# Attention outputs evicted by ScalarE and added by GpSimd, statistics moved, two weights loaded in an earlier layer, fewer filler products

## The edit

In each attention layer, the output tiles of batches 0 to 5 are copied out of `misc` by ScalarE, with the bias, into `rfull`, and GpSimd adds them from there to `X`; batches 6 and 7 stay with VectorE. The load of the reciprocals into `rfull` waits for the additions. The statistics of batches 0 to 5 are taken two batches later, in steps 3 and 4; the moments that follow start in step 5 of the last batch. `wr` and `w1` of the last layer get SBUF of their own, and are loaded at the start of the second attention layer's last batch. The fillers behind the last step go from twelve to nine.

```diff
--- attention
+        BY_VECTOR = B - 2
...
             if name[0] == "o":
-                return x_set, 2 * b + int(name[1]) + 1
+                return x_set if b >= BY_VECTOR else o_set, 2 * b + int(name[1]) + 1
...  SyncE, load_reciprocals(b), before it fills rfull
                 if b >= 1:
                     sp.wait_ge(att_set, 2 * b)
+                    own(sp)
+                    sp.wait_ge(x_set, 2 * min(b, BY_VECTOR))
...  SyncE, body
+                    if (b, s) == (B - 1, 0) and collected:
+                        for name in ("wr", "w1"):
+                            sp.dma_start(mem[name][:], dram[name]).then_inc(mem["ahead_in"], 16)
...  TensorE, behind the last step
-                    keep_warm(st[:, 1, :], 12, N)
+                    keep_warm(st[:, 1, :], 9, N)
...  ScalarE, unit_out
+                elif b < BY_VECTOR:
+                    t = int(name[1])
+                    act.wait_ge(o_made, 2 * b + t + 1)
+                    nc.scalar.activation(rfull[:, t, :], misc[:], ACT.Identity, bias=bo_all[:, t:t + 1])\
+                      .then_inc(o_set, 1)
...  VectorE, unit_out
-                elif name[0] == "o":
+                elif name[0] == "o" and b >= BY_VECTOR:
...  VectorE, step
-                if b == B - 1 and s == 1:
+                if b == B - 1 and s == 5:
                     moments = moments_to_follow()
...
-                if b >= 1 and quad == O_QUAD and at == 2:
+                if b == B - 1 and quad == O_QUAD and at == 2:
                     moments_of(b - 1, 0)
-                if b >= 2 and s == 0:
-                    moments_of(b - 2, 1)
+                if b >= 2 and s in (3, 4):
+                    moments_of(b - 2, s - 3)
...  GpSimd, body
                 for s in range(STEPS):
+                    if s == 0 and b >= 2:
+                        add_outputs(b - 2, 1)
+                    if s == STEPS - 1 and 1 <= b <= BY_VECTOR:
+                        add_outputs(b - 1, 0)
...
+            def add_outputs(b, t):
+                pool.wait_ge(o_set, 2 * b + t + 1)
+                i = CT * b + t
+                pool.tensor_tensor(X[:, i, :], X[:, i, :], rfull[:, t, :], ALU.add).then_inc(x_set, 1)
--- routed_sum
-        w1, w3, w2 = (sb(n, [128, KT, N], F32) for n in ("w1", "w3", "w2"))
-        wr = sb("wr", [128, KT, R_N], F32)
+        w1, wr = mem["w1"], mem["wr"]
+        w3, w2 = (sb(n, [128, KT, N], F32) for n in ("w3", "w2"))
...  SyncE
-            for n, t, name in ((0, wr, "wr"), (0, w1, "w1"), (1, w3, "w3"), (1, w2, "w2")):
-                sp.dma_start(t[:], d[name]).then_inc(weights_in[n], 16)
+            for t, name in ((w3, "w3"), (w2, "w2")):
+                sp.dma_start(t[:], d[name]).then_inc(weights_in, 16)
...  TensorE
-                    pe.wait_ge(weights_in[1], 32)
+                    pe.wait_ge(weights_in, 32)
...
-            pe.wait_ge(weights_in[0], 32)
+            pe.wait_ge(mem["ahead_in"], 48)
--- program, between the mixture and the second attention layer
+        mem["w1"] = ctx.enter_context(nc.sbuf_tensor("w1", [128, KT, N], F32))
+        mem["wr"] = ctx.enter_context(nc.sbuf_tensor("wr", [128, KT, R_N], F32))
```

More of the change, by code:

```diff
@@ L314, in attention @@
         att_set = sem("att_set")
+        o_set = sem("o_set")
         x_set = sem("x_set")
@@ L523, in body @@
                     if (b, s) == (1, 0) and "gate_w" in dram:
-                        sp.dma_start(mem["gate_w"][:], dram["gate_w"]).then_inc(mem["gate_in"], 16)
+                        sp.dma_start(mem["gate_w"][:], dram["gate_w"]).then_inc(mem["ahead_in"], 16)
+                    if (b, s) == (B - 1, 0) and collected:
+                        for name in ("wr", "w1"):
+                            sp.dma_start(mem[name][:], dram[name]).then_inc(mem["ahead_in"], 16)
                     if s == 1 and b >= 1:
@@ L1296, in _ @@
                 if t == 0:
-                    pe.wait_ge(mem["gate_in"], 16)
+                    pe.wait_ge(mem["ahead_in"], 16)
                     logits_of(0)
@@ L1633, in routed_sum @@
         acc = pb("acc", [R_N, N], F32)
-        weights_in = [sem(f"weights_in{n}") for n in range(2)]
+        weights_in = sem("weights_in")
         xl_set, turned, xT_set = sem("xl_set"), sem("turned"), sem("xT_set")
@@ L1854, in program @@
         }
-        for name in ("passed", "moments_chain", "made", "gate_in"):
+        for name in ("passed", "moments_chain", "made", "ahead_in"):
             mem[name] = ctx.enter_context(nc.semaphore(name))
@@ L1864, in program @@
         mixture(nc, d, X, mem, norms["m0"])
-        attention(nc, "a1", layers[1], X, mem, 0.25, Collected(nc, ctx, X, mem), True, norms["a1"], norms["m1"])
+        mem["w1"] = ctx.enter_context(nc.sbuf_tensor("w1", [128, KT, N], F32))
+        mem["wr"] = ctx.enter_context(nc.sbuf_tensor("wr", [128, KT, R_N], F32))
+        attention(nc, "a1", layers[1] | {k: d[k] for k in ("w1", "wr")}, X, mem, 0.25, Collected(nc, ctx, X, mem), True, norms["a1"], norms["m1"])
         routed_sum(nc, d, X, mem, norms["m1"], out)
```

## The computation

```python
x = x + xattn0(layernorm(x), ctx)   # 16 heads of 16, with rotary embedding
x = x + moe(layernorm(x))           # 64 experts, top 6 of a softmax, plus a shared expert
x = x + xattn1(layernorm(x), ctx)   # 16 heads of 16
x = x + ffn2(layernorm(x))          # top 2 of 8 gates; h = silu(silu(x w1') w3') w2', summed by gate into 8 rows

def xattn(x, c):                    # Wo, bo are Wm, bm in layer 0
    q, k, v = (W @ y + b for each of Wq x, Wk c, Wv c)
    p = softmax(q k' * scale)       # per head, 512 x 512
    return Wo @ (p v) + bo
```

## Where the time went without the edit

| | |
|---|---|
| time, median of 3 | 1720.25 us |
| profiled execution, own time | 1720.74 us |
| its span | 1719.0 us, granted clock 0.983 |
| busy: TensorE, VectorE, ScalarE, GpSimd | 96%, 62%, 49%, 43% of the span |
| row maxima, VectorE, each layer | 512 of 0.68 us |
| output tile added by VectorE | 15 per layer recorded from `misc`, 0.74 us each |
| statistic of one finished tile, VectorE | 0.68 us |
| TensorE's waits for `misc` from VectorE, first layer | 2.2 us in 6 |
| granted clock 1547.5 to 1550.0, 1550.0 to 1554.3, 1554.3 to 1556.0, 1556.0 to 1562.0 us | 1.00, 0.87, 0.50, 0.66 |
| filler products behind the first layer's last step | 10.57 us from 514.22 us |

### Its profile

How to read it: one execution, slowest core, us unless ns; L and a number is a source line. 1 busy time by engine, 2 the same in 40 slices (tenths; PEclk the granted TensorE clock), 3 DMA queues, 4 the chain that set the end, 5 groups by cost and what they waited for, 6 DMA issues and landing times. The chain is left out here.

```text
span 1719.0 us, 30476 instructions
## 1 busy us (share of the span) xinstructions
PE 1652.4 (96%) x10568; PEld 790.0 (46%) x10568; DVE 1072.2 (62%) x2232; ACT 847.0 (49%) x1653; POOL 746.9 (43%) x669
## 2 busy tenths in 40 slices
PE   9899999999998999999999978899999999998998
PEld 5333333333334554788877843233332333336764
DVE  5987888788875773222222258687788787863221
ACT  1377777777673331222222210577766777653443
POOL 5847665756102776211111147867766643000000
PEclk9899999999999999999999988899999999999999
DMA  7544555355317301899999767889678835204000
GB/s 201 81 90 102 113 114 108 86 112 103 60 32 258 98 26 27 273 352 350 349 348 346 254 212 132 147 157 164 144 161 160 162 85 101 64 13 160 0 0 12
DMA packets 121229, 247.51 MB, mean 144 GB/s; under 512 B 24466, under 2 KB 25874, under 8 KB 120724
## 3 DMA queue, kind: packets, MB, share of 16 engines
q1 hardware_dynamic: 90804, 186.21, 40.6%
q0 software_dynamic: 20480, 42.04, 11.9%
q10 hardware_dynamic: 9824, 17.70, 2.9%
HBM read 153.05 MB, written 40.47 MB: 113 GB/s over the span
## 5 line engine op out<-in xcount | busy, mean ns | idle before, releaser
L855 DVE TENSOR_REDUCE a1mx<-a1sc 128x1 f32<-128x512 f32 x512 | 331.5, 683 | 87.1 <-PE a1sc L607 86.7
L855 DVE TENSOR_REDUCE a0mx<-a0sc 128x1 f32<-128x512 f32 x512 | 328.1, 684 | 76.0 <-PE a0sc L607 75.7
L794 ACT ACTIVATE a0probs<-a0st 128x512 f32<-128x512 f32 x512 | 277.7, 595 | 145.5 <-PE a0st L628 143.7
L794 ACT ACTIVATE a1probs<-a1st 128x512 f32<-128x512 f32 x512 | 277.7, 594 | 140.2 <-PE a1st L628 137.4
L1339 PEld LDWEIGHTS m0up<-m0gxT,m0w 128*128 128x128 f32 x1536 | 181.4, 192 | 31.6 <-issue 31.6
L1339 PE MATMUL m0up<-m0gxT,m0w 128*128 128x128 f32 x1536 | 182.0, 275 | 1.6 <-ACT m0gxT L1404 1.6
L1584 POOL DMA_INDIRECT m0gx<-token_rows,m0tokens x64 | 61.0, 954 | 238.3 <-PE m0tp L1318 227.7
L642 PE MATMUL a0o_ps<-a0probs,a0vz 128*32 128x512 f32 x1024 | 137.2, 608 | 0.2 <-ACT a0probs L794 0.2
L642 PE MATMUL a1o_ps<-a1probs,a1vz 128*32 128x512 f32 x1024 | 136.6, 605 | 0.2 <-ACT a1probs L794 0.2
L628 PE MATMUL a1st<-a1qst,a1kst 49*128 49x512 f32 x512 | 130.2, 502 | 4.9 <-DMA a1qst<-a1mrow 4.8
L138 POOL DMA_INDIRECT X<-expert_rows,index x72 | 112.9, 1568 | 49.7 <-DMA X<-expert_rows,index 34.1
(11 more groups left out here) (273 smaller groups left out, 2555.6 us busy)
## 6 DMA issues: line engine op xcount, KB each, us to landing
m0w<-in_gate_up SPq DMA_DIRECT2D x64, 768.0 KB, 6.2
m0w<-in_down SPq DMA_DIRECT2D x64, 256.0 KB, 6.8
expert_rows<-m0eo ACTq DMA_DIRECT2D x64, 256.0 KB, 7.3
a0kst<-a0halves SPq DMA_DIRECT2D x96, 128.0 KB, 4.5
a1kst<-a1halves SPq DMA_DIRECT2D x96, 128.0 KB
a0qst<-a0halves SPq DMA_DIRECT2D x93, 128.0 KB, 4.4
a1qst<-a1halves SPq DMA_DIRECT2D x93, 128.0 KB, 5.2
m0w<-in_down SPq DMA_DIRECT2D x64, 128.0 KB, 8.5
```

Of the source, the lines that this page charges most:

```text
L794: nc.scalar.activation(probs[g % PROBS][:, 2 * pair + e, :], st[:, n % BANKS, :], ACT.Exp, scale=scale).then_inc(exp_set, 1)
L855: dve.tensor_reduce(mx[q % 2][:, col:col + 1], sc[:, sc_use[gs, j] % BANKS, :], AX.X, ALU.max, negate=True).then_inc(max_set, 1)
```

## A guess before measuring

The prediction took TensorE to set the pace in both attention layers. Weights -6.3, fillers -5.3, and outputs less moved statistics -2.5 took 1720.25 us to 1706 us, range 1697 to 1714.

## Measured

The edit hardly moved the run time (-0.49%).

| | before | after |
|---|---|---|
| time, median of 7 | 1721.43 us (1717.31 to 1724.14) | 1712.82 us (1709.06 to 1715.06) |
| ratio | | 0.9951, 95% interval 0.9939 to 0.9963 |
| span of the profiled execution | 1719.0 us | 1712.6 us |

The change is worth 8.6 us, half a per cent, where 14 were forecast. The forecast's range holds the time, close to its upper end. The ratio lies at the edge of the case that the forecast held likeliest, faster by over 0.5%, and its interval reaches to both sides of that edge.

What follows compares the result with a forecast made beforehand.

Steps and rivals of the forecast that it cites:

- the case that the forecast held likeliest: Whole kernel: faster by over 0.5%, chance 0.81, against 0.15 for within 0.5% and 0.04 for slower by over 0.5%.
- The fillers: End of both attention layers: nine filler products instead of twelve, TensorE still finds its data; -5.3 us together.
- The weights loaded ahead: Start of last layer: the 3.8 us wait for `w1` goes and most of the clock's 2.7 us returns; -6.3 us together.
- without the gap I expect most of these 2.7 us back: Last layer's first tile: logits and products slowed by the granted clock at 0.50 regain most of 2.7 us.
- The outputs: Both attention layers: TensorE's waits of 2.2 and 2.3 us for VectorE to empty the bank go; nearly 4 us gained.
- GpSimd's additions: Attention layers: off the path, holding back only gathers issued far ahead; no cost counted.
- The statistics and moments: Steps 3 and 4, where VectorE also shuffles (first layer) or works through moments (second): 1.5 us given back.
- The prediction's strongest counter-case: Steps 3 and 4: 24 moved statistics each pass 0.68 us to TensorE, 16 us, ending at 1722 us; no separate chance.

## Review

### Why the prediction was right in its direction and too large in its size

The kernel got faster by 8.6 us, from 1721.4 to 1712.8, where 14 were forecast. In the two profiled executions three parts gained 13.7 us, and one part, the new places of the statistics and the moments, gave 5.1 back. A quad below is four of a batch's sixteen steps; its length is read from the intervals between ScalarE's copies of the weighed values, one per quad.

- **The fillers**, forecast at 5.3 us: right. The nine filler products end 2.6 us sooner in each attention layer, and the products behind them start at once. With twelve fillers again the kernel took 1717.0 us.
- **The weights loaded ahead**, forecast at 6.3 us, of which 2.5 were to be the clock's: the wait went, the clock did not come back. The step that failed was "without the gap I expect most of these 2.7 us back". With the weights in place TensorE still had almost nothing to do from 1545.0 to 1548.3 us (one transposition of 0.66 us), the granted clock fell to 0.5, and the first tile's products took 6.18 us where the second's took 3.82. From the last addition of the attention layer to the end of the first tile's products it took 14.3 us before and 11.1 after, 3.2 less. Four filler products of 256 columns in the empty stretch kept the clock at 1.00, and it took 8.0 us: only there were the 6.3 us of the forecast reached. What the clock cost differs between executions: in three runs that leave this stretch as the change made it (VectorE emptying the bank again, statistics in steps 6 and 7, twelve fillers), it stayed down for 3.4 us instead of 6.8, and the stretch took 9.6 us, so 1.5 to 3.1 us are the clock's. The Trainium skill (TensorE: Matmul & The Clock Gate, Part 1: The HAM clock gate) says that TensorE's clock is set by how busy the engine has been recently; these traces agree, 0.50 behind the empty stretch and 1.00 behind the filled one.
- **The outputs**, forecast at 4 us gained: right in kind, somewhat small. TensorE's waits for VectorE to empty the projection bank, 2.2 and 2.3 us in the two layers, are gone from the trace. The quad with the outputs shortened by 0.37 to 0.51 us in each of 12 batches, 5.3 us. With VectorE emptying the bank again and all else as changed, the kernel took 1717.99 us and these quads were as long as before. GpSimd's additions held nothing back that was seen.
- **The statistics and moments**, forecast to give back 1.5 us: they gave back 5.1, the term that was mis-sized most. The prediction's strongest counter-case, that VectorE, late in steps 3 and 4, passes the whole 0.68 us of each of the 24 moved statistics on to TensorE, was there in part. (Its 1722 us count the 1.5 us given back a second time; without them it is about 1721.) In the first layer a statistic stands right behind a shuffle in step 3, 1.4 us of work on VectorE between two row maxima, and TensorE waits for the score bank: about 0.6 us per batch, 2.6 in all. In the second layer, without shuffles, the same steps cost 0.5 us in all. What the prediction did not price at all was the start of the moments in step 5 of the last batch: 1.6 us in each layer, less the 0.6 that they had cost in step 1. With the moments from step 8, where VectorE has no row maxima left, that quad fell from 14.1 to 12.5 us. With the statistics in steps 6 and 7 as well, the kernel took 1702.6 us, 10 less than the changed one, of which the quads show some 6.

So the main cause of the measured gain is three separate stretches in which TensorE stood waiting or made products that nobody needed: the fillers (5.2 us), the bank of the outputs (5.3) and the load (3.2). The main cause of the missing 6 us is work that had to move with them, and the clock: VectorE's small tasks landed where row maxima were due (5.1 us, 3.6 more than forecast), and the clock stayed down (3.1 in the profiled execution). That the time still fell within the forecast's range owes something to luck: the outputs gained 1.3 us more than forecast, and without them it would have been 1714.1 us, at the range's end.

### What to carry to other kernels

When an engine is relieved in one step, look at where its displaced work lands: the same 0.68 us cost 0.6 us behind a shuffle and nothing three steps later. In this kernel, removing a wait in front of TensorE did not bring its clock back, as the engine stayed empty for other reasons; read the clock of the stretch that will remain, and fill it if need be. Fillers were worth cutting down towards the moment at which the transfer that they cover ends. A change of 0.5 us in a step that recurs can be read from a regular instruction's intervals where whole times, 5 us apart from run to run, cannot show it.

### What the runs showed of the hardware

VectorE's small instructions of the moments, 128x12, took 0.16 us in the kernel before and 0.74 and 0.71 us where the change put two of them beside GpSimd's multiplication of `att` (480.98 to 483.49 us, two instructions). VectorE's timeline of the kernel after:

```profile
481.55 0.74 DVE L194 TENSOR_SCALAR m0minus<-m0moment 128x12 f32<-128x12 f32 x1
482.21 0.68 DVE L870 TENSOR_REDUCE a0mx<-a0sc 128x1 f32<-128x512 f32 x1
482.81 0.71 DVE L197 TENSOR_SCALAR m0var<-m0moment 128x12 f32<-128x12 f32 x1
483.44 0.68 DVE L870 TENSOR_REDUCE a0mx<-a0sc 128x1 f32<-128x512 f32 x1
484.04 0.15 DVE L200 TENSOR_SCALAR m0err<-m0var 128x12 int32<-128x12 int32 x1
```

Each of the two ends 0.03 us behind one of GpSimd's instructions (482.26 and 483.49 us), the next takes 0.15 us again, and the row maxima beside them keep their 0.68. With the moments from step 8, behind GpSimd's work, they took 0.17 us. The Trainium skill (SBUF — State Buffer, Who interferes with whom) says that VectorE and GpSimd share a pair of ports as an exclusive lock which a `tensor_scalar` may need and a `tensor_reduce` does not; the trace agrees.

How much of the moments' cost these two are can be read from the runs that left the moments in step 5, as the two met GpSimd's multiplication at other points there. In nine such quads (both layers of the changed kernel, of the run with filler products in the last layer, of that with twelve fillers and of that with the late load, and the second layer with outputs by VectorE; its first had a lower clock) the two took 0.82 to 1.51 us together, and the quad 13.46 to 14.15 us: the quad less the two is 12.63 to 12.65 us in all nine. So what the two lose goes on to TensorE in full. In the kernel before they took 0.32 us together, and this quad, without them, 12.54. Of the 1.6 us in the changed kernel 1.1 to 1.2 are thus the two's being held, and 0.4 the rest of the moments.

The granted clock also fell once in the middle of a busy stretch, to 0.57 from 1210 to 1214 us in the profile after, with TensorE busy for 3.28 of the 4 us ahead of it; it cost 1.5 us. With the outputs emptied by VectorE it fell so from 1161 to 1165 us, with 3.27 of the 4 us ahead busy, and cost 1.6 (a quad of 17.50 us instead of 15.93). What brought it on stays open.
